# A sorted mixture of experts: four neighbouring rows for a partition in DRAM, row loads and stores from ScalarE's queue, and routing of later quarters among the tiles

## The chip, the cores and the metric

The kernel runs on one core of a Trainium2 chip. Five engines work beside each other, each through its own instructions in order: TensorE (PE, with its weight loads shown as PEld), VectorE (DVE), ScalarE (ACT), GpSimd (POOL) and SyncE (SP), which here only issues DMAs. They meet through semaphores. The metric is the time of one execution on the device in microseconds (us); the kernel before takes 1182.12 us, the median of three runs (1179.58 to 1186.35).

## The reference

The program is a stack of four blocks on 2048 tokens of 128 numbers, each added to its input after a layer norm: attention, a mixture of 16 experts, four Mamba layers, and a second mixture of 8 experts. The change touches the second mixture alone:

```
n = layer_norm(x, g1, be1);  x = x + n + (n @ mix_w + mix_b)
res = x;  n = layer_norm(x, g2, be2);  flat = n.reshape(-1, 128)
probs = softmax(flat @ router_w)                    # 8 experts
topw, topi = top_k(probs, 2)
h = silu(einsum('td,edf->tef', flat, w1) + b1)      # 128 -> 512
y = einsum('tef,efd->ted', h, w2) + b2              # 512 -> 128
out = sum over the two chosen experts of topw * y;  x = res + out
```

## The kernel before

All four blocks are written out by hand, each engine's instructions in one list. Up to about 935 us the attention, the first mixture and the recurrence run. The second mixture (class `Routed`) does not compute all experts for all tokens: it sorts the tokens by expert.

The 2048 tokens are four *quarters* of 512. They are routed in three *groups*: quarter 0, quarters 1 and 2 together, quarter 3. For a group the kernel chooses two experts for each token ("choose"), counts on PE how many tokens each expert has ("rank"), and works out on DVE a row number for each token and choice ("dispatch", `vector_dispatch`, from L1114). POOL then copies each token's normalised row with indirect DMAs to that row of a DRAM tensor `sorted_x` (`pool_scatter`, L1167), eight for a quarter. There every stretch of 128 rows, a *tile*, belongs to one expert. A group of one quarter has 15 tiles, the group of two has 23: 53 in all.

The tiles of a group are then computed one by one. For tile j, SP loads the expert's weights (514 KB, `sp_slot`, L974) into one of four slots, PE multiplies the rows with the first matrix (L1055), ACT applies silu (`act_hidden`, L1073), and PE multiplies with the second matrix (L1064), one tile behind. Rows come in *bunches* of four tiles: SP loads a bunch (`sp_rows`, L981; `f_x_rows<-sorted_x`), PE transposes it (L1046), DVE scales it into `f_xT` (L1096); when four tiles are done DVE copies the results (L1110) and SP stores them (`sp_store`, L989; `sorted_y<-y_rows`). In DRAM row 128 t + p is what partition p holds of tile t, so a bunch of four tiles is, for each partition, four separate pieces of 512 bytes. Bunches 0 and 1 of a group are loaded once the group's scatter has landed; the later ones stand on SP between the weight loads, as do the stores, and SP waits at a store until DVE has copied the results. At the end POOL gathers each token's two result rows ("fetch", L1178), and DVE adds them with their gates ("combine", L1186), normalises ("after", "last") and SP writes the output.

What comes ahead of the tiles for a quarter is a string of *pieces* that hand over from engine to engine: "residual" (statistics on DVE, a power on POOL, L460), "add" (normalise on DVE, add on POOL, L1386), "twice" (statistics, power of both, POOL L480), "both" (two normalised copies on DVE, L486 and L489; a bias on POOL, L1397), "turn" (transpose on PE, scale on ACT), "mix" (PE, L1262), "into" (add and statistics on DVE, power on POOL), "rows" (normalise, DVE L465), "norm", "logits", "centre" (with an exponential on ACT), "choose", "gates", "bias". Four lists set their order on every engine at once: OPENING and pieces named in `mixtures_and_recurrence` stand beside the last steps of the recurrence, ENDING after it and ahead of the first tile, AMONG behind the tile (g, j) that is named, CLOSING after the last tile. An engine takes its part of each piece in this order, whatever it waits for.

Of the kernel before, what the change touches and what calls it, by code (L numbers as in the profile page):

```python
# [9 lines left out]
U32 = mybir.dt.uint32  # L10
# [874 lines left out]
class Routed(Experts):  # L885
# [5 lines left out]
    def tiles(g):  # L891
# [6 lines left out]
    AMONG = {(0, 0): (("norm", 2),), (0, 1): (("turn", 3),), (0, 2): (("logits", 2),), (0, 3): (("centre", 2),), (0, 4): (("choose", 2),),  # L898
             (0, 5): (("rank", 1),), (0, 6): (("dispatch", 1),), (0, 7): (("mix", 3),), (0, 8): (("gates", 2),), (0, 9): (("into", 3),),
             (0, 10): (("bias", 2),), (0, 11): (("rows", 3),), (0, 13): (("norm", 3),),  # L900
             (1, 0): (("logits", 3),), (1, 1): (("centre", 3),), (1, 2): (("choose", 3),), (1, 4): (("rank", 2),), (1, 5): (("dispatch", 2),),
             (1, 6): (("gates", 3),), (1, 7): (("fetch", 0),), (1, 8): (("bias", 3),), (1, 16): (("combine", 0),), (1, 17): (("after", 0),),
             (1, 19): (("last", 0),),
             (2, 2): (("fetch", 1),), (2, 3): (("fetch", 2),), (2, 9): (("combine", 1),), (2, 10): (("after", 1),), (2, 12): (("last", 1), ("combine", 2)),
             (2, 13): (("after", 2),)}
    CLOSING = (("last", 2), ("fetch", 3), ("combine", 3), ("after", 3), ("last", 3))
    OPENING = (("turn", 0), ("mix", 0), ("norm", 0), ("logits", 0), ("turn", 1))

    def __init__(self, mem, *args, **named):
# [30 lines left out]
        mem.places, mem.expert_of = carve(4, 8).bitcast(U32), carve(3, 32).bitcast(U32)  # L940
        self.xT, self.x_rows = mem.f_xT[:], mem.f_rows[:]
# [170 lines left out]
    def vector_dispatch(self, v, g):  # L1112
# [5 lines left out]
        tiles, ends, begins, places, places_sum, held = (small[:, i, :] for i in range(6))  # L1118
        large = mem.d_large
# [37 lines left out]
    def pool_scatter(self, gp, g):  # L1157
# [4 lines left out]
        if g == 0:  # L1162
            gp.wait_ge(mem.filled, 48)
# [45 lines left out]
def experts_after_mamba(mem, before, norms, x_all, xm, x2, w, at, b1, cols_ready, y_rows, out, out_done, x_done):  # L1209
# [9 lines left out]
    def sync(sp):  # L1219
# [3 lines left out]
        for g in range(3):  # L1223
# [65 lines left out]
    def scalar(a):  # L1289
# [11 lines left out]
        def tile(g, j):  # L1301
            if (g, j) == (0, 0):
                a.wait_ge(x_done, 32)
            if j < ex.tiles(g):
                ex.act_hidden(a, g, j)

        return Parts(piece=piece, tile=tile)

    def vector(v):
        link = chain(v, steps_ready)  # L1310

        def opening():
            link(v.memset(mem.ones_square, 1.0))
# [1185 lines left out]
```

## Time and profile before

| | |
|---|---|
| median of three runs | 1182.12 us |
| the profiled execution: its time, its span | 1180.35 us, 1178.6 us |
| PE, PEld busy | 86%, 73% of the span |
| DVE, ACT, POOL busy | 63%, 53%, 41% of the span |
| DMA | 60.86 MB, 53928 packets, of them 43856 under 2 KB |
| weight loads of the sorted tiles | 53 of 514.0 KB |
| row loads, row stores | 14 and 14, of 256.0 KB or 192.0 KB |

The span is cut into 40 slices of 29.5 us on the page. PE stands at 9 tenths or more in nearly all of them up to slice 30 and falls to 4 to 8 in the last nine, the sorted mixture; there the DMA, idle through the recurrence, comes up to 4 to 8 tenths. A difference of engine busy time therefore tells little: what the sorted mixture is worth is read from its own stretch, 935 to 1179 us, by asking what each first matmul of a tile waited for.

### The profile page before, as it was taken

How to read it: one execution, taken by the hardware profiler on the slowest of the kernel's cores; microseconds unless marked ns; L12 is line 12 of the kernel's file. 1: busy time of each engine (PE TensorE's matmuls, PEld its weight loads, DVE VectorE, ACT ScalarE, POOL GpSimd, SP SyncE). 2: the span in 40 equal slices, each digit the busy share in tenths (PEclk: the TensorE clock that was granted, in tenths of full speed). 3: DMA queues.
4: the chain of work that ended last, by engine and by line, in shares of the span. 5: the costliest groups of instructions: out<-in, count | busy, mean ns of one | idle time of the engine just before them, and what ended most of it. 6: DMA issues, size and time to landing. Idle time of an engine off the chain costs nothing.

```text
span 1178.6 us, 21942 instructions
## 1 busy us (share of the span) xinstructions
PE 1015.1 (86%) x7527; PEld 860.8 (73%) x7527; DVE 739.8 (63%) x2160; ACT 627.2 (53%) x1368; POOL 482.9 (41%) x511
## 2 busy tenths in 40 slices
PE   4899999994899999999999999999997648587670
PEld 4677777773899999997788878878875538487570
DVE  3777777763265636546888888888888764133033
ACT  3588877880253534455666766776663105244230
POOL 4455555553041411233463564554344341414323
PEclk9899999997899999999999999999999558979885
DMA  3950000002010000000000010000000024758672
GB/s 97 198 124 0 0 0 0 0 1 83 17 46 1 2 1 28 1 28 1 1 28 1 1 28 1 2 1 1 1 1 1 13 95 145 217 155 269 193 220 60
DMA packets 53928, 60.86 MB, mean 52 GB/s; under 512 B 6568, under 2 KB 43856, under 8 KB 53840
## 3 DMA queue, kind: packets, MB, share of 16 engines
q1 hardware_dynamic: 51792, 55.52, 17.0%
q0 software_dynamic: 2048, 4.20, 1.1%
q8 instruction: 51, 0.84, 0.3%
q14 instruction: 37, 0.30, 0.1%
HBM read 49.60 MB, written 14.30 MB: 54 GB/s over the span
## 4 chain that ended last, share of the span: by engine, by line
PE 44%; DVE 10%; ACT 7%; issue 5%; DMA 5%; POOL 4%; SPq 1%; POOLq 0%; DVEq 0%; ACTq 0%
PE ps L603 10%; DMA f_x_rows<-sorted_x 3%; PE ps L1665 3%; PE ps L593 3%; PE ps L761 3%; PE ps L595 3%; PE ps L594 2%; PE ps L1055 2%; PE ps L1667 2%; PE ps L1666 2%; DVE m_M L1872 2%; POOL sorted_x L1167 2%; PE ps L1641 2%; PE ps L1064 2%; PE ps L1714 1%
## 5 line engine op out<-in xcount | busy, mean ns | idle before, releaser
L302 POOL TENSOR_TENSOR probs<-probs,rden 128x1024 f32<-128x1024 f32 x64 | 121.3, 1896 | 111.4 <-DVE rden L279 111.4
L633 ACT ACTIVATE tokens_b<-ps,cols 128x512 f32<-128x512 f32 x128 | 81.1, 684 | 117.8 <-PE ps L595 117.8
L707 DVE SCALAR_TENSOR_TENSOR tokens_a<-ps,gates,tokens_a 128x128 f32<-128x128 f32 x256 | 72.0, 344 | 111.1 <-PE ps L603 110.6
L603 PEld LDWEIGHTS ps<-W,tokens_b 128*128 128x128 f32 x1024 | 124.1, 192 | 5.1
L228 ACT ACTIVATE probs<-ps,nm 128x256 f32<-128x256 f32 x256 | 118.4, 482 | 11.9 <-DVE nm L271 11.9
L603 PE MATMUL ps<-W,tokens_b 128*128 128x128 f32 x1024 | 124.6, 275 | 0.0
L460 POOL TENSOR_TENSOR norm<-norm,neg_half 128x4 f32<-128x4 f32 x28 | 28.7, 1024 | 212.9 <-DVE norm L456 212.9
L1073 ACT ACTIVATE f_hid<-ps,f_w 128x128 f32<-128x128 f32 x212 | 60.4, 370 | 95.9 <-PE ps L1055 95.8
L221 ACT COPY probsT<-ps 128x1024 f32<-128x1024 f32 x64 | 64.8, 1013 | 44.8 <-PE ps L194 42.3
L271 DVE TENSOR_REDUCE nm<-ps 128x4 f32<-128x1024 f32 x64 | 78.3, 1224 | 4.6 <-PE ps L186 3.1
L1665 PE MATMUL ps<-m_xh,m_Wh 128*128 128x512 f32 x192 | 78.9, 411 | 2.7 <-issue 2.5
L1055 PE MATMUL ps<-f_xT,f_w 128*128 128x128 f32 x424 | 65.2, 302 | 13.8 <-DMA f_w<-packed 8.2
L1667 PE MATMUL ps<-m_xl,m_Wh 128*128 128x512 f32 x192 | 75.9, 396 | 0.0
L1666 PE MATMUL ps<-m_xh,m_Wl 128*128 128x512 f32 x192 | 75.9, 395 | 0.0
L1872 DVE TENSOR_TENSOR_SCAN m_M<-ps,limit 128x1024 f32<-128x1024 f32 x32 | 73.1, 2285 | 0.9 <-PE ps L1609 0.4
L1055 PEld LDWEIGHTS ps<-f_xT,f_w 128*128 128x128 f32 x424 | 58.6, 214 | 18.0 <-DMA f_w<-packed 11.4
L194 PE MATMUL ps<-ident,probs 128*128 128x128 f32 x512 | 70.2, 280 | 1.0 <-ACT probsT L221 1.0
L205 PE MATMUL ps<-probsT,stage_a 128*64 128x256 f32 x512 | 69.4, 392 | 0.6 <-DVE heads_out L260 0.6
L194 PEld LDWEIGHTS ps<-ident,probs 128*128 128x128 f32 x512 | 55.2, 141 | 10.5 <-issue 2.5
L1855 ACT ACTIVATE m_sq<-m_y 128x512 f32<-128x512 f32 x32 | 20.2, 632 | 78.3 <-DVE m_y L1959 78.3
L1064 PE MATMUL ps<-f_w,f_hid 128*128 128x128 f32 x424 | 58.5, 283 | 1.5 <-ACT f_hid L1073 1.3
L593 PE MATMUL ps<-high,W1h 128*128 128x512 f32 x128 | 56.3, 440 | 0.0
(296 smaller groups left out, 2673.0 us busy)
## 6 DMA issues: line engine op xcount, KB each, us to landing
f_w<-packed SPq DMA_DIRECT2D x53, 514.0 KB, 4.8
packed<-in_L_ffn_w_dram SPq DMA_DIRECT2D x16, 256.0 KB, 10.6
W<-in_L_ffn_w_dram SPq DMA_DIRECT2D x32, 128.0 KB, 2.4
m_cw<-in_L_attn_conv_w_dram SPq DMA_DIRECT2D x4, 768.0 KB, 4.0
f_x_rows<-sorted_x SPq DMA_DIRECT2D x11, 256.0 KB, 5.6
sorted_y<-y_rows SPq DMA_DIRECT2D x11, 256.0 KB, 5.3
sorted_x<-rows SPq DMA_DIRECT2D x2, 960.0 KB, 8.8
sorted_x<-rows SPq DMA_DIRECT2D x1, 1472.0 KB, 11.4
```

The lines of the kernel that those rows point to most:

```text
L194: last = pe.transpose(T[:, tt, h, :], pr[:, j3 % 4, h, tt * P:(tt + 1) * P], ident[:])
L228: last = a.activation(pr[:, j % 4, h, :], S[:, j % 2, i, :], ACT.Exp, bias=nm[:, j % 2, i:i + 1], accum_out=den[:, j % 4, h:h + 1])
L302: g.tensor_tensor(slot, slot, rden[:, j1 % 4, :].rearrange("p (w o) -> p w o", o=1).broadcast_to([P, W, 256]), ALU.mult).then_inc(s["n_rea ...
L593: pe.matmul(out, mem.W1h[:, n, half], mem.xh[:, q % 2, :], start=True, stop=False)
L603: last = pe.matmul(self.Y[:, j % 2, t * P:(t + 1) * P], self.hidden[:, j % 2, h, t * P:(t + 1) * P], mem.W2[:, unit, h, :], start=(h == 0) ...
L633: last = a.activation(self.hidden[:, k % 2, h, :], self.H[:, (k + self.flip) % 2, h, :], self.func, bias=self.bias_of(n, h))
L1055: last = pe.matmul(self.ps[:, u % 2, c * P:(c + 1) * P], self.slot[u % 4][:, c * P:(c + 1) * P], self.xT[:, n % 2, (j % 4) * P:(j % 4 + 1) ...
L1064: last = pe.matmul(self.ps[:, 4 + n % 2, (j % 4) * P:(j % 4 + 1) * P], self.hid[:, u % 4, c, :], self.slot[u % 4][:, 512 + c * P:512 + (c ...
L1665: pe.matmul(out, wh, xh[:, :, t], start=(k == 0), stop=False)
L1666: pe.matmul(out, wl, xh[:, :, t], start=False, stop=False)
L1667: last = pe.matmul(out, wh, xl[:, :, t], start=False, stop=(k == len(terms) - 1))
L1872: v.tensor_tensor_scan(m.M[:, par, :], decay, mem.limit[:].rearrange("p k t -> p (k t)"), RESET, ALU.add, ALU.max).then_inc(s["scan_ready" ...
```

## The change

Three things change together.

1. **Rows in DRAM.** The row number is permuted within each bunch of 512 rows: tile t, partition p goes to row 4 p + t instead of 128 t + p. A partition's four tiles are neighbours, one piece of 2048 bytes. DVE works the number out with integer operations on bits, in place of two subtractions; the constants for it are five small memsets in the recurrence's first step. The DRAM tensors are rounded up to whole bunches, and the places of `sorted_y` that no store reaches are zeroed at the start of the program.
2. **Queues.** The later row loads (bunch 2 and on) and all row stores are issued by ACT between its silu steps, not by SP between the weight loads.
3. **Order.** "both 1", "residual 2", "add 2" and "turn 1" leave the last steps of the recurrence, and a large part of ENDING moves among the tiles of group 0. The rank and dispatch of quarters 1 and 2 stand behind tile 11 of group 0, before behind tiles 5 and 6. At the end, combine 2 stands one tile earlier.

```diff
-    ENDING = (("rank", 0), ("dispatch", 0), ("mix", 1), ("gates", 0), ("twice", 2), ("into", 1), ("both", 2), ("bias", 0),
-              ("rows", 1), ("norm", 1), ("turn", 2), ("residual", 3), ("logits", 1), ("centre", 1), ("add", 3), ("mix", 2),
-              ("choose", 1), ("twice", 3), ("into", 2), ("both", 3), ("gates", 1), ("bias", 1), ("rows", 2))
...
-             (0, 5): (("rank", 1),), (0, 6): (("dispatch", 1),), (0, 7): (("mix", 3),), (0, 8): (("gates", 2),), (0, 9): (("into", 3),),
...
+    ENDING = (("rank", 0), ("dispatch", 0), ("both", 1), ("gates", 0), ("residual", 2), ("bias", 0), ("turn", 1), ("add", 2), ("mix", 1),
+              ("residual", 3), ("twice", 2), ("into", 1), ("add", 3), ("rows", 1), ("both", 2))
+    AMONG = {(0, 0): (("norm", 1),), (0, 1): (("turn", 2),), (0, 2): (("logits", 1), ("mix", 2)), (0, 3): (("centre", 1),),
+             (0, 4): (("into", 2),), (0, 5): (("choose", 1),), (0, 6): (("rows", 2), ("twice", 3)), (0, 7): (("norm", 2), ("gates", 1)),
+             (0, 8): (("logits", 2),), (0, 9): (("centre", 2), ("bias", 1)), (0, 10): (("choose", 2),), (0, 11): (("rank", 1), ("dispatch", 1)),
...
+    def in_bunch(self, rows, b, size):
+
+        return rows[512 * b:512 * b + 512, :].rearrange("(p t) d -> p t d", t=4)[:, 0:size // P, :]
...
-        link(v.tensor_scalar(of_rows[:, :, 0, :], by_quarter(places), -1.0, None, ALU.add))
-        link(v.tensor_scalar(of_rows[:, :, 1, :], by_quarter(held), -1.0, None, ALU.add))
...
+        link(v.tensor_scalar(whole, places[:, 0:2 * n], -1.0, None, ALU.add))
+        link(v.tensor_tensor(part, whole, ones_127, ALU.bitwise_and))
+        link(v.tensor_tensor(part, part, two, ALU.logical_shift_left))
+        link(v.tensor_tensor(other, whole, seven, ALU.logical_shift_right))
...
-                if j % 4 == 1 and j // 4 + 2 < ex.bunches(g):
-                    ex.sp_rows(sp, g, j // 4 + 2)
-                if j % 4 == 3 or j == ex.tiles(g) - 1:
-                    ex.sp_store(sp, y_rows, g, j // 4)
...
             if j < ex.tiles(g):
                 ex.act_hidden(a, g, j)
+            if j % 4 == 1 and j // 4 + 2 < ex.bunches(g):
+                ex.rows_load(a, g, j // 4 + 2)
+            if j % 4 == 2 and j > 4:
+                ex.rows_store(a, y_rows, g, j // 4 - 1)
+            if j == ex.tiles(g):
+                ex.rows_store(a, y_rows, g, ex.bunches(g) - 1)
```

How the instructions stand, at three places. POOL from the scatter of group 0 to the scatter of group 1, before (L1167 is an indirect DMA, L480 and L460 the powers, L1397 the bias of "both", L1386 the add of "add"; `f_near` and `stage_a` hold the rows of the quarters):

```order
L1167 DMA sorted_x<-f_near,f_spare 1920x128 x8
L480 TENSOR_TENSOR norm<-norm,neg_half 128x4x2
L460 TENSOR_TENSOR norm<-norm,neg_half 128x4
L1397 TENSOR_TENSOR tokens_b<-tokens_b,mix_b 128x512
L460 TENSOR_TENSOR norm<-norm,neg_half 128x4
L1386 TENSOR_TENSOR x_all<-x_all,tokens_a 128x512
L480 TENSOR_TENSOR norm<-norm,neg_half 128x4x2
L460 TENSOR_TENSOR norm<-norm,neg_half 128x4
L1397 TENSOR_TENSOR tokens_b<-tokens_b,mix_b 128x512
L1167 DMA sorted_x<-f_near,f_spare 2944x128 x8
```

The same stretch of POOL now (the scatter is L1180, the bias L1414, the add L1403):

```order
L1180 DMA sorted_x<-f_near,f_spare 2048x128 x8
L1414 TENSOR_TENSOR tokens_b<-tokens_b,mix_b 128x512
L460 TENSOR_TENSOR norm<-norm,neg_half 128x4
L1403 TENSOR_TENSOR x_all<-x_all,tokens_a 128x512
L460 TENSOR_TENSOR norm<-norm,neg_half 128x4
L480 TENSOR_TENSOR norm<-norm,neg_half 128x4x2
L460 TENSOR_TENSOR norm<-norm,neg_half 128x4
L1403 TENSOR_TENSOR x_all<-x_all,tokens_a 128x512
L1414 TENSOR_TENSOR tokens_b<-tokens_b,mix_b 128x512
L460 TENSOR_TENSOR norm<-norm,neg_half 128x4
L480 TENSOR_TENSOR norm<-norm,neg_half 128x4x2
L1180 DMA sorted_x<-f_near,f_spare 3072x128 x8
```

Between the two scatters POOL has ten instructions where it had eight: the bias of "both 1" and the power and add of "residual 2" and "add 2" now stand behind the first scatter, and the bias of "both 3" behind the second. The last two powers of the list ("into 2", "twice 3") belong to tiles 4 and 6.

DVE in dispatch 0, from the masked keys to the row numbers, before:

```order
L1139 TENSOR_TENSOR f_spare<-f_spare 128x32
L1140 TENSOR_REDUCE f_spare<-f_spare 128x4
L1141 TENSOR_REDUCE f_spare<-f_spare 128x4
L1142 TENSOR_TENSOR f_spare<-f_spare 128x4
L1143 TENSOR_SCALAR f_spare<-f_spare 128x4
L1144 TENSOR_SCALAR f_spare<-f_spare 128x4
```

And now:

```order
L1146 TENSOR_TENSOR f_spare<-f_spare 128x32
L1147 TENSOR_REDUCE f_spare<-f_spare 128x4
L1148 TENSOR_REDUCE f_spare<-f_spare 128x4
L1149 TENSOR_TENSOR f_spare<-f_spare 128x4
L1150 TENSOR_SCALAR f_spare_too<-f_spare 128x8
L1151 TENSOR_TENSOR f_spare_too<-f_spare_too 128x8
L1152 TENSOR_TENSOR f_spare_too<-f_spare_too 128x8
L1153 TENSOR_TENSOR f_spare_too<-f_spare_too 128x8
L1154 TENSOR_TENSOR f_spare_too<-f_spare_too 128x8
L1155 TENSOR_TENSOR f_spare_too<-f_spare_too 128x8
L1156 TENSOR_TENSOR f_spare_too<-f_spare_too 128x8
L1157 TENSOR_TENSOR f_spare<-f_spare_too 128x8
```

Two instructions became eight, in one dependent string ahead of the scatter.

ACT over the first tiles of group 0, before (L1073 is silu, L1082 the scaling of "turn" and "norm", L618 the exponential of "centre"; a table load stands at each change of function):

```order
L1073 ACT_TABLE_LOAD
L1073 ACTIVATE f_hid<-ps,f_w 128x128 x4
L1082 ACTIVATE nT<-ps,cols 128x512
L1073 ACTIVATE f_hid<-ps,f_w 128x128 x4
L1082 ACTIVATE nT<-ps,cols 128x512
L1073 ACTIVATE f_hid<-ps,f_w 128x128 x8
L618 ACT_TABLE_LOAD
L618 ACTIVATE r_exp<-r_exp 128x32
L1073 ACT_TABLE_LOAD
L1073 ACTIVATE f_hid<-ps,f_w 128x128 x20
```

And now (silu is L1080, the scaling L1089, the row load L990, the row store L996):

```order
L1080 ACT_TABLE_LOAD
L1080 ACTIVATE f_hid<-ps,f_w 128x128 x4
L1089 ACTIVATE nT<-ps,cols 128x512
L1080 ACTIVATE f_hid<-ps,f_w 128x128 x4
L990 DMA f_x_rows<-sorted_x 128x512
L1089 ACTIVATE nT<-ps,cols 128x512
L1080 ACTIVATE f_hid<-ps,f_w 128x128 x8
L618 ACT_TABLE_LOAD
L618 ACTIVATE r_exp<-r_exp 128x32
L1080 ACT_TABLE_LOAD
L1080 ACTIVATE f_hid<-ps,f_w 128x128 x8
L990 DMA f_x_rows<-sorted_x 128x384
```

The DMAs stand behind the silu steps of tiles 1 and 5, and the exponential seen here is quarter 1's, which before came ahead of the first tile.

## Rows read from the trace of the kernel before

**Rows 1.** Windows: busy us of PE, PEld, DVE, ACT, POOL; clock, DMA share, GB/s
```profile
935.00:974.70 39.70, 15.45 (x64) 12.38 (x63) 26.43 (x119) 2.93 (x5) 18.14 (x16) 0.50 0.24 80
1034.80:1098.50 63.70, 54.87 (x423) 52.25 (x423) 19.56 (x71) 29.55 (x96) 17.70 (x18) 0.93 0.75 223
```

**Rows 2.** Waits from 900 us on: us in total, times, longest us
```profile
PE ps L1046 <- DMA f_x_rows<-sorted_x: 25.3, 8, 7.9
```

**Rows 3.** Timeline, end of the recurrence: start, us, engine, line, what
```profile
908.60 1.10 DVE L486 TENSOR_SCALAR f_near<-x_all,norm 128x128 f32<-128x128 f32 x4
...
922.49 1.09 PE L996 MATMUL ps<-ident,f_near 128*128 128x128 f32 x4
```

**Rows 4.** Timeline of DVE and POOL, scatter of group 0 and what follows
```profile
938.15 0.17 DVE L1144 TENSOR_SCALAR f_spare<-f_spare 128x4 uint32<-128x4 f32 x1
...
938.68 1.22 POOL L1167 DMA_INDIRECT sorted_x<-f_near,f_spare  x1 [4.01 <-DVEq L1145]
...
948.79 1.69 POOL L480 TENSOR_TENSOR norm<-norm,neg_half 128x8 f32<-128x8 f32 x1
950.45 1.02 POOL L460 TENSOR_TENSOR norm<-norm,neg_half 128x4 f32<-128x4 f32 x1
...
962.27 1.26 POOL L1386 TENSOR_TENSOR x_all<-x_all,tokens_a 128x512 f32<-128x512 f32 x1 [4.70 <-DVE tokens_a L465]
```

**Rows 5.** Timeline of DVE and PE, the last pieces ahead of the first tile
```profile
968.15 0.87 DVE L451 BATCH_NORM_STATS2 norm<-tokens_b 128x6 f32<-128x128 f32 x4
...
969.55 1.11 DVE L486 TENSOR_SCALAR stage_a<-x_all,norm 128x128 f32<-128x128 f32 x4
...
972.51 1.38 DVE L465 TENSOR_SCALAR stage_a<-tokens_b,norm 128x128 f32<-128x128 f32 x4 [0.22 <-DVE tokens_a L1353]
...
974.75 2.05 PE L1055 MATMUL ps<-f_xT,f_w 128*128 128x128 f32 x8 [3.46 <-DVE f_xT L1096]
```

**Rows 6.** Timeline, group 0's tiles to the start of group 1
```profile
950.15 0.93 SPq L981 DMA_DIRECT2D f_x_rows<-sorted_x  x2
...
985.74 1.28 ACT L618 ACT_TABLE_LOAD   x1
...
990.76 0.33 PE L1033 MATMUL ps<-f_spare,upto 128*128 128x64 f32 x2
...
997.62 1.06 POOL L1167 DMA_INDIRECT sorted_x<-f_near,f_spare  x1 [24.58 <-DVEq L1145]
...
1026.88 1.14 SPq L981 DMA_DIRECT2D f_x_rows<-sorted_x  x2
...
1034.86 2.05 PE L1055 MATMUL ps<-f_xT,f_w 128*128 128x128 f32 x8 [0.95 <-issue]
```

**Rows 7.** Row loads by tile: issue ns and landing us, min/median/max
```profile
L981 SPq DMA_DIRECT2D f_x_rows<-sorted_x x14: 382/433/1393, 950.2 to 1131.2; - x14
...
DMA to landing us min/median/max: 2.9/5.3/6.6
```

**Rows 8.** Windows: tiles 4 to 22 of group 1; row loads alone; weights and scatter
```profile
1047.30:1095.00 47.70, 39.70 (x333) 37.55 (x331) 15.80 (x52) 21.00 (x73) 17.70 (x18) 1.00 0.88 264
951.00:954.00 3.00, 0.00 (x0) 0.00 (x0) 2.78 (x9) 0.00 (x0) 1.51 (x2) 0.50 0.61 178
943.00:948.00 5.00, 2.04 (x8) 1.77 (x8) 1.43 (x9) 0.00 (x0) 3.78 (x5) 0.50 1.01 368
```

**Rows 9.** Timeline, start of group 2 and a wait for rows in it
```profile
1099.71 0.43 SPq L989 DMA_DIRECT2D sorted_y<-y_rows  x1
...
1123.05 1.11 PE L1046 MATMUL ps<-ident,f_x_rows 128*128 128x128 f32 x4 [2.98 <-DMA f_x_rows<-sorted_x]
```

**Rows 10.** Timeline, the end: last matmul, copy of its results, last fetch
```profile
1150.23 1.16 PE L1064 MATMUL ps<-f_w,f_hid 128*128 128x128 f32 x8 [0.34 <-ACT f_hid L1073]
...
1151.56 0.56 DVE L1110 COPY y_rows<-ps 128x384 f32<-128x384 f32 x1
...
1155.41 1.01 POOL L1178 DMA_INDIRECT f_got<-sorted_y,f_spare  x1 [0.16 <-issue]
```

More of the change, by code:

```diff
@@ new lines @@
+    ENDING = (("rank", 0), ("dispatch", 0), ("both", 1), ("gates", 0), ("residual", 2), ("bias", 0), ("turn", 1), ("add", 2), ("mix", 1),
[3 more added lines that the diff above has]
+             (0, 8): (("logits", 2),), (0, 9): (("centre", 2), ("bias", 1)), (0, 10): (("choose", 2),), (0, 11): (("rank", 1), ("dispatch", 1)),
+             (0, 12): (("gates", 2), ("both", 3)), (0, 13): (("bias", 2),), (0, 14): (("turn", 3),),
+             (1, 0): (("mix", 3),), (1, 2): (("into", 3),), (1, 3): (("rows", 3),), (1, 4): (("norm", 3),), (1, 5): (("logits", 3),),
+             (1, 6): (("centre", 3),), (1, 7): (("choose", 3),), (1, 8): (("rank", 2), ("dispatch", 2)), (1, 9): (("gates", 3),),
+             (1, 10): (("bias", 3), ("fetch", 0)), (1, 17): (("combine", 0),), (1, 18): (("after", 0),), (1, 20): (("last", 0),),
+             (2, 1): (("fetch", 1),), (2, 2): (("fetch", 2),), (2, 8): (("combine", 1),), (2, 9): (("after", 1),),
+             (2, 11): (("last", 1), ("combine", 2)), (2, 13): (("after", 2),)}
@@ L906 @@
     CLOSING = (("last", 2), ("fetch", 3), ("combine", 3), ("after", 3), ("last", 3))
-    OPENING = (("turn", 0), ("mix", 0), ("norm", 0), ("logits", 0), ("turn", 1))
+    OPENING = (("turn", 0), ("mix", 0), ("norm", 0), ("logits", 0))
     def __init__(self, mem, *args, **named):
@@ L1089, in vector_xT @@
     def vector_xT(self, v, g, b):
-        n, of = self.first_bunch(g) + b, self.bunch(g, b)
-        size = of.stop - of.start
+        n, size = self.first_bunch(g) + b, self.bunch(g, b)
         v.wait_ge(self.x_mm, n + 1)
@@ L1118, in vector_dispatch @@
         tiles, ends, begins, places, places_sum, held = (small[:, i, :] for i in range(6))
+        whole, part, other = (mem.d_whole[:, i, 0:2 * n] for i in range(3))
+        ones_127, two, seven, three, upper = (mem.d_bits[:, i, 0:2 * n] for i in range(5))
         large = mem.d_large
@@ L2160, in beside @@
                     second.piece("logits", 0)
-                    second.piece("turn", 1)
             for M in range(16):
@@ L2189, in beside @@
                     second.piece("centre", 0)
-                    second.piece("turn", 1)
             for M in range(16):
@@ L2215, in beside @@
                     second.piece("twice", M - 14)
-                if (M, p, place) in ((14, 0, 1), (15, 0, 1)):
-                    second.piece("both", M - 14)
+                if (M, p, place) == (14, 0, 1):
+                    second.piece("both", 0)
                 if (M, p, place) == (15, 0, 1):
@@ L2223, in beside @@
                     second.piece("centre", 0)
-                    second.piece("residual", 2)
                 if (M, p, place) == (15, 1, 2):
                     second.piece("choose", 0)
-                    second.piece("add", 2)
             for M in range(16):
@@ L2254, in beside @@
                     second.piece("into", 0)
-                if (M, p, place) == (15, 1, 1):
-                    second.piece("both", 1)
-                if (M, p, place) == (15, 1, 2):
-                    second.piece("residual", 2)
             for M in range(16):
@@ L2264, in _ @@
             middle.last_root()
-            second.piece("add", 2)
             two.ex.run(g, second.tile, second.piece)
```

74 lines of the change are left out of this document (38 added, 36 removed).

## The prediction, made before the changed kernel ran

> **What bounds the kernel now.** I read the page's slices first: TensorE is the bound until the recurrence ends, and after that no engine is. The busy times by stretch say the same of the two places that the change touches [rows 1]. From 935 to 974.7 us, ahead of the first sorted tile, PE works 15.45 of 39.70 us, DVE 26.43 and POOL 18.14: a string of pieces that hand over from engine to engine. In group 1's tiles PE works 54.87 of 63.70 us and the DMA engines 0.75 of the time, so neither is full. Then the list of waits: PE's largest in this stretch is for row loads, 25.3 us in 8 waits, the longest 7.9 [rows 2]. Last the timeline, where I looked at each first matmul of a group and asked what came last before it. For group 0 it is the string of pieces (first matmul at 974.75 [rows 5]; its rows were asked for at 950.15 [rows 6]). For group 1 it is a row load issued at 1026.88, with the matmul at 1034.86 [rows 6]. For group 2 again a row load, behind a store on SP at 1099.71 [rows 9].
>
> **The end of the recurrence.** "both 1" leaves DVE there: the row at 908.60 shows 1.10 us for one of its two copies, and the second is as long, 2.1 together less their overlap, so about 2.0 [rows 3]. "turn 1" leaves PE: 1.09 us [rows 3]. Both lie on the chain there, DVE's first and PE's after it; "residual 2" and "add 2" lay in DVE's waits. So dispatch 0 begins up to 3.1 us earlier, and at least 0, if another engine is next. I take 3.1. The five memsets in the recurrence's first step are linked; at 0.17 us and a hop each (the smallest DVE step [rows 4]) they cost up to 1 us or, beside PE, nothing: I take 0.5.
>
> **The row numbers.** Two instructions become eight, in a string ahead of the scatter. Six more at 0.17 us [rows 4], and a semaphore hop that I estimate at 0.03, make 1.2 us for each dispatch. The integer operations themselves are not in the trace. If one took as long as a reduction over a hundred elements it would be 0.3, so 1.8 in all; if two overlapped, 1.0. The first scatter then starts at 938.68 − 3.1 + 1.2 = 936.8. Eight indirect DMAs hold POOL for 948.79 − 938.68 = 10.1 us [rows 4], so POOL is free at 946.9.
>
> **The string ahead of the first tile.** What is left of it begins with POOL and goes: bias of "both 1" 1.26 (the shape of the add in rows 4), power 1.02, normalise of "add 2" 1.11, POOL's add 1.26 [rows 4, 5]; statistics of "twice 2" 1.40 (969.55 − 968.15), "into 1" with an add of about 0.7 and statistics 1.40, its power 1.02, "rows 1" 1.38, "both 2" 2.0, and 0.9 to the first matmul (974.75 less the end of the last normalise at 973.89) [rows 5]. The sum is 13.5 us, with eight hops of 0.1 some 14.2. Before, the same way took 974.75 − 948.79 = 26.0. The first tile comes at 946.9 + 14.2 = 961.1, or 13.7 us earlier. Its rows are there by then: asked for 1.4 us after the scatter [rows 4, 6], and landed within 6.6 [rows 7].
>
> **Twelve tiles to the second dispatch.** Most of this gain is given back, because rank 1 stands behind tile 11, not 5. Before, six tiles with pieces took 990.76 − 974.75 = 16.0 us [rows 5, 6], 2.67 a tile. Twelve at that pace take 32.0. This pace includes one change of ACT's function for "centre 2" (1.28 us a load, two loads [rows 6]); now there are two such, one per six tiles as before. At three places PE now waits inside a tile, each for about one step of 0.8 to 1.4 us: "mix 2" for "centre 1", "norm 2" for "rows 2", "gates 1" for the scaling of "norm 2". I add 3.0. Rank 1 starts at 961.1 + 35.0 = 996.1. From there to the scatter's first DMA it is 997.62 − 990.76 = 6.9, with the longer dispatch 8.1; sixteen DMAs take 20.2 (twice rows 4); the lag to the row load is 1.4; a row load with nothing beside it lands in 2.9 [rows 7]; transposes 1.1 [rows 9] and the 0.9 above. Group 1's first matmul comes at 996.1 + 34.6 = 1030.7, against 1034.86: 4.2 us gained. The last three tiles of group 0 lie under the scatter. The bounds: at 2.2 us a tile and no waits, 13 gained; at 3.3, some 3 lost.
>
> **Row loads and stores from ACT.** In group 1 eighteen tiles start in 47.70 us, 2.65 each, with the DMA engines 0.88 busy [rows 8]. Of the 25.3 us of waits for rows [rows 2], two of about 7.9 are starts of groups and stay; some 9.5 lie inside groups, 2.98 of it in one [rows 9]. ACT issues a row load after its silu step, not behind the second matmul, a weight load and perhaps a store on SP. Nor does the load then stand in SP's queue behind weights. The larger pieces help too. Two row loads alone kept the engines busy 0.61 × 3.0 us, 0.92 for one of 256 KB; weights and scatter moved 368 GB/s at full share, which would be 0.71 [rows 8]. That is 0.2 us less for each of 28 transfers, 5 us of DMA time at the most. On the other side ACT loses issue time, 0.43 us each [rows 7], in gaps it spends waiting for PE (it works 29.55 of 63.70 us [rows 1]); if that cover is gone, 22 of them cost 9.5. The gain lies between −3 (weights wait for what rows no longer do) and 14.5 (both in full). I take 8, near the waits for rows, half in group 1 and half in group 2. SP's store ahead of group 2's rows goes too: 0.4 [rows 9].
>
> The Trainium skill, in "DMA: Bandwidth & Descriptors" under "Issuing engines are not separate DMA queues", says that DMAs from several engines run on the same 16 DMA engines and that issuing from more than one saves only the issuing time. Its section "Queues, rings and completion order" says that SP and ACT each own a ring on each engine, served in turn. By the first these 8 us would shrink to little; by the second a row load need not wait for weights ahead of it. No row here shows ACT issuing a DMA.
>
> **The end.** The last second matmul ends at 1151.39, its copy at 1152.12, the last fetch starts at 1155.41 [rows 10]. With combine 2 and "after 2" earlier on DVE, "last 2" follows that copy at once, and POOL's add ahead of the fetch is done sooner: 0.8 gained. The store's landing then holds it.
>
> **Sum.** 4.2 + 8.0 + 0.4 + 0.8 − 0.5 = 12.9 us off the profiled execution's 1180.35, 1167.4. The median of three lies 1.8 above that execution, so I predict 1169.
>
> **Rivals.**
> *The same engines, the same pace.* The DMA share of 0.88 [rows 8] is near enough to full that rows only change places with weights; the 8 us go: 1177. For it: the share. Against: 2.98 us in which PE waits for rows alone [rows 9].
> *The second scatter comes late.* At 3.3 us a tile group 1 starts 3 us later than before, not 4.2 earlier: 1176. For it: more handovers in each tile. Against: PE's own work in the tiles is unchanged.
> *ACT becomes the bound, and it is slower.* Its DMA issues stand ahead of the next silu, and PE's second matmul waits for that. SP's issue took 0.43 us in the middle and 1.39 at most [rows 7]. If ACT's 22 cost 0.9 each on the path, the pace gains nothing and 20 us are added: 1169 + 8 + 20 = 1197; at 1.39 it is 1208. It decides from about 0.6 each, where 13 us eat up the gain. For it: PE is one tile behind ACT throughout. Against: ACT is idle more than half of group 1.
> *More is gained.* The waits for rows go in full and tiles 0 to 11 run at 2.4: 6.5 + 3 more, 1159.
>
> **How the numbers follow.** Forecast 0.48 (its own range 1163 to 1175), same pace 0.17, late scatter 0.13, ACT 0.10, more 0.12. A measurement of this kernel can tell about 0.5% from no change, so faster begins below 1176.2 and slower above 1188.0. Faster: nearly all of the forecast (0.46), the last case, and a share of the two that lie at the border (0.07 and 0.05): 0.70. Slower: ACT and a little of the late scatter, 0.11. Same: 0.19. The range for 8 in 10 reaches from 1158 (the last case) to 1181 (both border cases with some us to spare); what is left out is mostly ACT's.
>
> **What would show it.** First sorted matmul near 961, group 1's near 1031, PE idle for some 20 us before that. Waits of PE for row loads inside groups down to a third, those for weights somewhat up. Packets down by about 10000. An ACT issue shorter than 0.5 us. I am wrong if rank 1 starts after 1000, if PE's second matmuls wait for silu behind ACT's DMA issues, or if tiles keep 2.65 us with no wait for rows left.

## The result and the profile after

The changed kernel takes 1173.55 us (median of 7 runs, 1171.52 to 1175.49), the kernel before beside it 1180.6 (7 runs): a ratio of 0.9934, 95% interval 0.9912 to 0.9956. It is faster by 0.66%, inside the range and 4.5 us above the forecast of 1169. The profiled execution took 1171.52 us (span 1169.8), against 1180.35 (span 1178.6) before: 8.8 us less.

The stages first, on the timeline of the changed kernel (start, us, engine, line; L1062 is the first matmul of a tile, L1040 the first matmul of "rank", L1180 a scatter, L990 a row load, L1053 the transposes of rows, L1191 a fetch):

```profile
934.35 1.22 POOL L1180 DMA_INDIRECT sorted_x<-f_near,f_spare  x1 [6.39 <-DVEq L1158]
...
959.19 1.19 PE L1062 MATMUL ps<-f_xT,f_w 128*128 128x128 f32 x4 [8.75 <-DVE f_xT L1102]
...
995.41 0.33 PE L1040 MATMUL ps<-f_spare,upto 128*128 128x64 f32 x2
...
1003.74 1.06 POOL L1180 DMA_INDIRECT sorted_x<-f_near,f_spare  x1 [17.55 <-DVEq L1158]
...
1025.05 0.81 SPq L990 DMA_DIRECT2D f_x_rows<-sorted_x  x2
1027.90 1.12 PE L1053 MATMUL ps<-ident,f_x_rows 128*128 128x128 f32 x4 [18.38 <-DMA f_x_rows<-sorted_x]
1029.97 1.41 PE L1062 MATMUL ps<-f_xT,f_w 128*128 128x128 f32 x5 [0.95 <-issue]
...
1101.72 1.62 PE L1062 MATMUL ps<-f_xT,f_w 128*128 128x128 f32 x6 [0.95 <-issue]
...
1142.20 1.16 PE L1071 MATMUL ps<-f_w,f_hid 128*128 128x128 f32 x8 [0.34 <-ACT f_hid L1080]
...
1146.57 1.01 POOL L1191 DMA_INDIRECT f_got<-sorted_y,f_spare  x1 [0.26 <-issue]
```

Against [rows 4 to 6, 9, 10]: the first tile comes 15.6 us earlier, rank 1 is 4.7 us later, group 1 starts 4.9 us earlier. From there to the end of its last second matmul (1092.43, before 1098.59) it takes 62.5 us, before 63.7: 1.3 gained. The way to group 2 is 9.3 instead of 10.0, group 2 itself (to 1143.36, before 1151.39) 41.6 instead of 42.8, and the first of the last fetches starts 3.2 us after the last matmul, not 4.0. The sum: 4.9 + 1.3 + 0.7 + 1.2 + 0.8 = 8.9.

Not all of this is the change's. The recurrence's first scan on DVE, ahead of every piece that the change moves, already comes 1.5 us earlier (before, then now):

```profile
553.88 2.29 DVE L1872 TENSOR_TENSOR_SCAN m_M<-ps,limit 128x1024 f32<-128x1024 f32 x1 [0.40 <-PE ps L1609]
```

```profile
552.40 2.29 DVE L1889 TENSOR_TENSOR_SCAN m_M<-ps,limit 128x1024 f32<-128x1024 f32 x1 [0.40 <-PE ps L1626]
```

In the profiles of the other kernels, most with the same beginning, it comes anywhere from 552.2 to 557.4. So about 3.4 of the 4.9 us at group 1's start belong to the change, and some 7.3 of the 8.8 in all, near the 7.1 between the medians. The stages of the tiles vary as well: a second profile of the changed kernel (e11 below) has 62.6 us for group 1 and 39.5 for group 2.

The windows of tiles 4 to 22 of group 1 (columns as in [rows 1]) show nearly the pace of before, 48.2 us for 18 tiles, 2.68 each against 2.65 [rows 8]:

```profile
1040.70:1088.90 48.20, 41.25 (x344) 38.98 (x344) 19.80 (x76) 24.73 (x77) 17.22 (x18) 1.00 0.83 263
```

That is the sum of two opposite effects. The new order puts pieces of quarter 3 ("norm 3", "logits 3") among these tiles, so that PE works 41.25 us there instead of 39.70. The same tiles take longer where the order is new and SP still issues the rows, in e1 (order alone, 2.81 us each) and in e2 (order and layout, 2.84 each), which are told below:

```profile
1043.50:1094.10 50.60, 41.38 (x344) 38.91 (x344) 18.21 (x68) 24.56 (x77) 16.39 (x17) 1.00 0.81 248
```

```profile
1041.10:1092.30 51.20, 41.47 (x344) 39.01 (x345) 19.94 (x76) 24.21 (x76) 17.42 (x18) 1.00 0.79 251
```

In these profiles the order costs the 18 tiles about 3 us, and ACT's queue gives about 3 us back.

PE's waits for loads in this stretch of the changed kernel (total us, times, longest):

```profile
PE ps L1062 <- DMA f_w<-packed: 7.5, 10, 1.4
```

and the same list of the kernel before, 1047.3 to 1095:

```profile
PE ps L1046 <- DMA f_x_rows<-sorted_x: 4.9, 3, 2.1
...
PE ps L1055 <- DMA f_w<-packed: 3.0, 6, 0.8
```

7.9 us in all before, 7.5 now. From 900 us on, the list of the changed kernel answers to [rows 2]:

```profile
PE ps L1053 <- DMA f_x_rows<-sorted_x: 32.1, 3, 18.4
...
PE ps L1062 <- DMA f_w<-packed: 13.8, 18, 2.3
```

Three waits for rows, each the start of a group: none is left inside one. In group 1's tiles the sum of all waits is about that of before, but the order alone had already brought waits for weights in: e2 has 7.1 us of them there and 2.8 for rows, so those 2.8 for rows are about what ACT's queue took away. What a weight wait hangs on is seen on the timeline around one slot of the changed kernel (L985 is the load of a tile's weights, 514 KB; L1071 the second matmul):

```profile
1060.80 1.16 PE L1062 MATMUL ps<-f_xT,f_w 128*128 128x128 f32 x8
...
1063.59 1.06 PE L1071 MATMUL ps<-f_w,f_hid 128*128 128x128 f32 x8
...
1065.40 0.34 SPq L985 DMA_DIRECT2D f_w<-packed  x1
...
1071.39 1.16 PE L1062 MATMUL ps<-f_xT,f_w 128*128 128x128 f32 x8 [1.42 <-DMA f_w<-packed]
```

The tile of 1060.80 gives its slot back when its second matmul, a tile later, is done (1064.65). SP asks for the next weights 0.75 us after that, and the tile four later, which uses the slot, starts 6.0 us after the request. Four tiles take hold (3.9) + request (0.75) + the way from request to start (6.0): 10.6 us here, 2.65 a tile. Such a sum comes out for any slot, because the tile four later is its end; what speaks for a limit is that PE waits for the load at that end, as it does at 10 of the 18 tiles. Theory B below says that this cycle sets the pace; theory A says that the 16 DMA engines do (0.83 busy).

### The profile page after: what moved, and what is told of

It is laid out like the page before. It is cut to its first block, busy times and chain, and to the rows that moved or that the text cites. A ratio compares the mean times of both kernels' runs of the same rounds, so it can differ in the third digit from the quotient of the medians.

```text
span 1169.8 us, 21969 instructions
## 1 busy us (share of the span) xinstructions
PE 1006.7 (86%) x7527; PEld 853.8 (73%) x7527; DVE 741.3 (63%) x2183; ACT 629.9 (54%) x1370; POOL 482.5 (41%) x511
## 2 busy tenths in 40 slices
DMA packets 44759, 61.24 MB, mean 52 GB/s; under 512 B 6616, under 2 KB 31872, under 8 KB 44672
## 3 DMA queue, kind: packets, MB, share of 16 engines
q0 software_dynamic: 2048, 4.20, 1.2%
## 4 chain that ended last, share of the span: by engine, by line
PE 45%; DVE 9%; ACT 7%; issue 6%; DMA 5%; POOL 4%; SPq 1%; POOLq 0%; DVEq 0%; ACTq 0%
PE ps L603 10%; DMA f_w<-packed 4%; PE ps L1682 3%; PE ps L1062 3%; PE ps L593 3%; PE ps L761 3%; PE ps L595 3%; PE ps L594 2%; PE ps L1683 2%; PE ps L1684 2%; POOL sorted_x L1180 2%; PE ps L1071 2%; DVE m_M L1889 2%; PE ps L1658 2%; PE ps L1731 1%
## 5 line engine op out<-in xcount | busy, mean ns | idle before, releaser
L460 POOL TENSOR_TENSOR norm<-norm,neg_half 128x4 f32<-128x4 f32 x28 | 28.7, 1024 | 230.7 <-DVE norm L456 230.6
L1080 ACT ACTIVATE f_hid<-ps,f_w 128x128 f32<-128x128 f32 x212 | 60.4, 370 | 100.7 <-PE ps L1062 100.5
L1062 PE MATMUL ps<-f_xT,f_w 128*128 128x128 f32 x424 | 64.7, 300 | 24.7 <-DMA f_w<-packed 13.8
L1062 PEld LDWEIGHTS ps<-f_xT,f_w 128*128 128x128 f32 x424 | 57.1, 209 | 30.2 <-DMA f_w<-packed 18.0
L1071 PE MATMUL ps<-f_w,f_hid 128*128 128x128 f32 x424 | 58.2, 282 | 1.5 <-ACT f_hid L1080 1.5
L2075 POOL TENSOR_TENSOR tokens_b<-m_sq 128x256 f32<-128x256 f32 x32 | 23.8, 744 | 79.7 <-ACT m_sq L1872 78.4
```

Of the source, the lines that this page charges most:

```text
L1062: last = pe.matmul(self.ps[:, u % 2, c * P:(c + 1) * P], self.slot[u % 4][:, c * P:(c + 1) * P], self.xT[:, n % 2, (j % 4) * P:(j % 4 + 1) ...
L1071: last = pe.matmul(self.ps[:, 4 + n % 2, (j % 4) * P:(j % 4 + 1) * P], self.hid[:, u % 4, c, :], self.slot[u % 4][:, 512 + c * P:512 + (c ...
```

## The experiments

Medians of each kernel and, in brackets, the ratio to the kernel before, measured beside it, with its 95% interval (before: 1181.17, 1182.2, 1181.49 us). An interval is 5 to 8 us wide, so a difference of 2 to 4 us between two of these kernels is not clear of noise by the medians alone; where such a difference is used, the traces are given with it.

**e11_changed_again**, the changed kernel once more. 

> The changed kernel itself once more, so that the runs of this call stand beside it: 1173.5 us, 1171 to 1176.


Measured: 1172.0 us (0.9919, 0.9898 to 0.9941). With the first measurement the changed kernel stands at 1172 to 1173.5.

**e1_order_only**: the kernel before with ENDING, AMONG, OPENING and the pieces beside the recurrence of the change, and nothing else of it.

```diff
-    ENDING = (("rank", 0), ("dispatch", 0), ("mix", 1), ("gates", 0), ("twice", 2), ("into", 1), ("both", 2), ("bias", 0),
+    ENDING = (("rank", 0), ("dispatch", 0), ("both", 1), ("gates", 0), ("residual", 2), ("bias", 0), ("turn", 1), ("add", 2), ("mix", 1),
...
-    OPENING = (("turn", 0), ("mix", 0), ("norm", 0), ("logits", 0), ("turn", 1))
+    OPENING = (("turn", 0), ("mix", 0), ("norm", 0), ("logits", 0))
```

> The kernel before with the new order of pieces alone; row layout and SP's row DMAs stay as before. Theory A (the 16 DMA engines carry a fixed load and set the pace of tiles 4 to 22; layout and queue are worth nothing there): the whole gain is the order's, and two dispatches are 1.2 us shorter than in the changed kernel, so 1171 to 1173 us, with 2.65 us a tile in group 1 and PE still waiting some 9 us for rows inside groups. Theory B (a weight load can go out only after the second matmul of the tile that held its slot, and four slots allow no shorter tile; waits for rows were a second limit and took about 2.5 us): 1175 us. The forecast's own sum (8.0 us for queue and pieces): 1178 us.


Measured: 1174.2 us (0.9956, 0.9928 to 0.9984), nearest to theory B's 1175, but the interval (1172.7 to 1179.3 us) holds A's 1173 and the forecast's 1178 too: this run alone does not choose. By the medians the order alone gives most of the whole change's gain. Its profiled execution lay 4.5 us above its median, 3.5 of them already at the recurrence's first scan (557.35), so its tiles can be read: 2.81 us each in group 1, as shown above.

**e2_rows_from_sp**: the changed kernel with SP's calls back at their places, ACT's taken out.

```diff
+                if j % 4 == 1 and j // 4 + 2 < ex.bunches(g):
+                    ex.rows_load(sp, g, j // 4 + 2)
+                if j % 4 == 3 or j == ex.tiles(g) - 1:
+                    ex.rows_store(sp, y_rows, g, j // 4)
...
-            if j % 4 == 1 and j // 4 + 2 < ex.bunches(g):
-                ex.rows_load(a, g, j // 4 + 2)
...
```

> The changed kernel with row loads and stores issued by SP at their places of before, layout and order new. Theory A: the same time as the changed kernel within 1 us (1173 to 1174.5), waits of PE for weights fall by as much as those for rows rise. Theory B: rows wait behind weights again, 1175 to 1177. If ACT's DMA issues cost anything on the path, it is faster than the changed kernel: under 1172.


Measured: 1175.59 us (0.9957, 0.9937 to 0.9977), 2.0 to 3.6 us slower than the changed kernel, as B expected, though the intervals overlap. The traces agree: four waits for rows are back inside groups, 39.7 us in 7 waits against 32.1 in 3, and waits for weights fall from 13.8 to 10.4. Theory A had them fall by as much as those for rows rise; it is 3.4 against 7.6.

**e3_old_layout**: the changed kernel with the rows' old places; eight instructions of a dispatch are one again.

```diff
-        return rows[512 * b:512 * b + 512, :].rearrange("(p t) d -> p t d", t=4)[:, 0:size // P, :]
+        return rows[512 * b:512 * b + size, :].rearrange("(t p) d -> p t d", p=P)
...
-        link(v.tensor_scalar(whole, places[:, 0:2 * n], -1.0, None, ALU.add))
-        link(v.tensor_tensor(part, whole, ones_127, ALU.bitwise_and))
...
-        link(v.tensor_tensor(of_rows, by_quarter(part), by_quarter(whole), ALU.bitwise_or))
+        link(v.tensor_scalar(of_rows, by_quarter(places[:, 0:2 * n]), -1.0, None, ALU.add))
```

> The changed kernel with 512-byte pieces again and without the six integer instructions, ACT's queue and the order stay. Theory A: the pieces cost the DMA engines up to 0.2 us for each of 28 transfers, up to 5 us, and two dispatches give back 2.4: 1173 to 1176, with a tile of 2.75 us in group 1. Theory B: the engines have room, so only the dispatches count: 1171, group 1's tiles 2.68 us as in the changed kernel.


Measured: 1169.5 us (0.9897, 0.9866 to 0.9929), 2.5 to 4.0 us faster than the changed kernel; tiles of 2.64 us and a group 1 of 62.5 us as there. A's 1173 to 1176 lies above the interval. The engines had room, as in B, and the new layout costs its dispatches: from rank to first scatter 6.25 and 6.73 us here, 7.67 and 8.33 in the changed kernel, 3.0 in all. What the pieces save is in the queue lists of that stretch of group 1 (packets, MB, share of the 16 engines; q10 carries ACT's rows), the changed kernel and then this one:

```profile
q10 hardware_dynamic: 1008, 1.77, 10.5%
```

```profile
q10 hardware_dynamic: 3568, 1.77, 12.5%
```

The same bytes in 3.5 times the packets take 5.94 us of the engines' time (12.5% of 47.5) instead of 5.06: 0.13 us a transfer of 256 KB. The row-load issues (minimum, median and maximum in ns), here and in the changed kernel, against 0.433 us on SP [rows 7]:

```profile
L990 ACTq DMA_DIRECT2D f_x_rows<-sorted_x x6: 366/366/367, 1034.6 to 1117.5; - x6
```

```profile
L990 ACTq DMA_DIRECT2D f_x_rows<-sorted_x x6: 326/326/327, 1035.8 to 1116.1; - x6
```

The Trainium skill ("DMA: Bandwidth & Descriptors", Specifications) puts the least transfer for full rate at 512 bytes. Here pieces of 512 bytes come near the rate of those of 2048, not quite to it: 5.94 against 5.06 us for the same bytes.

**e4_two_loads**: the changed kernel with another `sp_slot`; silu and the second matmul wait for `w_in` too.

```diff
-        wait(sp, self.second_mm, u - 3)
+        wait(sp, self.first_mm, u - 3)
...
-        sp.dma_start(self.slot[u % 4], self.mem.packed[bass.ds(e, 1), :, :].rearrange("o p f -> (o p) f")).then_inc(self.slot_in[u % 4], 16)
+        of = self.mem.packed[bass.ds(e, 1), :, :].rearrange("o p f -> (o p) f")
+        sp.dma_start(self.slot[u % 4][:, 0:512], of[:, 0:512]).then_inc(self.slot_in[u % 4], 16)
+        wait(sp, self.second_mm, u - 3)
+        sp.dma_start(self.slot[u % 4][:, 512:1028], of[:, 512:1028]).then_inc(self.w_in[u % 4], 16)
```

> The changed kernel with each tile's weights in two loads: the first matrix's as soon as the first matmul of the tile four before is done, the second matrix's and the bias after its second matmul. The same bytes. Theory A: no change, 1172 to 1175, 2.68 us a tile, DMA share 0.83 as before. Theory B: the first matmul's weights come a tile sooner, 2.3 to 2.4 us a tile in group 1, 5 us off group 1 and 3 off group 2: 1164 to 1167, waits of PE for weights from 13.8 us to under 5.


Measured: 1159.94 us (0.9821, 0.9788 to 0.9855), 12 to 13.6 us faster than the changed kernel with the same bytes. Tiles 4 to 22 of group 1 take 2.45 us each, all of group 2 2.15 from start to start (2.72 in the changed kernel, 2.58 in e11's profile). Theory A falls: the engines carried more in the same stretch than in any kernel without the second load, as the window of 1043 to 1088 shows (DMA share 0.89, 285 GB/s; PE 40.83 of 45.00):

```profile
1043.00:1088.00 45.00, 40.83 (x351) 39.42 (x351) 16.68 (x63) 25.14 (x80) 15.34 (x16) 1.00 0.89 285
```

PE's waits for weights in it, where the changed kernel had 7.5:

```profile
PE ps L1065 <- DMA f_w<-packed: 2.4, 3, 1.4
```

The gain is more than B expected, most of it in group 2 (33.7 us; 41.6 and, in e11's profile, 39.5 for the changed kernel) and on the way to it (7.4 instead of 9.3); group 1 takes 57.7 instead of 62.5.

**e9_two_loads_late**, the control, against e4: both loads stand behind the wait for the second matmul.

```diff
-        wait(sp, self.first_mm, u - 3)
+        wait(sp, self.second_mm, u - 3)
...
-        wait(sp, self.second_mm, u - 3)
```

> The control for e4_two_loads: two weight loads a tile, but both only after the second matmul of the tile four before. If what counted there is that the first matrix is asked for a tile sooner (theory B), most of the 13.6 us is lost: 1168 to 1172, a few us better than the changed kernel at most, since the first matrix lands as the first half. If two transfers instead of one made the difference: 1160 to 1162.


Measured: 1167.52 us (0.9883, 0.9859 to 0.9906). About 4.5 us of e4's gain come from two transfers (the first matrix need not wait for the second: 3.5 us median landing), some 7.5 from asking for the first matrix ahead of the second matmul. Whether the two transfers gain by landing in halves alone was not separated.

**e6_two_loads_rows_from_sp**: the edits of e4 and e2 together. 

> The changed kernel with two weight loads a tile, row loads and stores from SP. If the slots hid the worth of ACT's queue, as theory B has it, the waits for rows inside groups come back in full here and it is 5 to 8 us slower than e4_two_loads: 1165 to 1168. If the queue is worth what e2_rows_from_sp showed, 2 us slower: 1162.


Measured: 1166.63 us (0.9866, 0.9843 to 0.9889), 6.7 us slower than e4 (5.7 if each is set against the kernel before beside it). With e2 this makes a square: ACT's queue is worth 2.0 to 3.6 us by the medians with one weight load a tile and 5.7 to 6.7 with two. Waits from 900 us on, this kernel and then e4:

```profile
PE ps L1056 <- DMA f_x_rows<-sorted_x: 38.7, 7, 18.1
...
PE ps L1065 <- DMA f_w<-packed: 1.2, 3, 0.5
```

```profile
PE ps L1056 <- DMA f_x_rows<-sorted_x: 29.5, 3, 18.3
...
PE ps L1065 <- DMA f_w<-packed: 4.1, 6, 1.4
```

Here PE waits for rows, four times inside groups, and hardly for weights: by these waits two limits stand behind each other, and lifting one shows the other. By the times alone, 2.0 to 3.6 against 5.7 to 6.7, this is not clear of noise. The Trainium skill ("DMA: Bandwidth & Descriptors", "Issuing engines are not separate DMA queues") says that a second issuing engine saves only the time it takes to issue. By that the queue would be worth little, as in e2; e6 shows more. A row load on SP stands behind SP's wait for a slot, and this wait is long beside the 0.43 us of an issue. From 1025 to 1130 us of e6, SP waits for second matmuls ahead of weight loads:

```profile
SPq L988 <- PE ps L1075: 21.7, 18, 3.4
```

The later row loads of group 1 are asked for 8.9, 18.8, 32.2 and 41.7 us after the group's first matmul in e6, and 5.8, 13.8, 26.0 and 35.3 us after it in e4. So ACT asks 3 to 6 us sooner, far more than the issuing saves.

**e5_two_loads_old_layout**: the edits of e4 and e3 together. 

> The changed kernel with two weight loads a tile, and with 512-byte row pieces and no integer instructions. With the limit of four slots lifted, what are large pieces worth? If as little as in e3_old_layout, it is 3 to 4 us faster than e4_two_loads: 1156 to 1157. If the DMA engines are near enough to full now (0.89 in group 1) that 28 transfers of small pieces tell, up to 0.2 us each, it is as slow as e4_two_loads or slower: 1160 to 1162.


Measured: 1156.43 us (0.9802, 0.9771 to 0.9833), 3.5 us faster than e4 by the medians, with intervals that overlap; group 1 takes 57.7 us in both. The large pieces gain nothing there that a trace shows.

**e7_early_rank**: the changed kernel with another AMONG in group 0.

```diff
-    AMONG = {(0, 0): (("norm", 1),), (0, 1): (("turn", 2),), (0, 2): (("logits", 1), ("mix", 2)), (0, 3): (("centre", 1),),
...
-             (0, 8): (("logits", 2),), (0, 9): (("centre", 2), ("bias", 1)), (0, 10): (("choose", 2),), (0, 11): (("rank", 1), ("dispatch", 1)),
...
+    AMONG = {(0, 0): (("norm", 1),), (0, 1): (("logits", 1), ("centre", 1), ("turn", 2)), (0, 2): (("mix", 2), ("into", 2)),
+             (0, 3): (("choose", 1), ("rows", 2)), (0, 4): (("norm", 2), ("twice", 3)), (0, 5): (("logits", 2), ("centre", 2)),
+             (0, 6): (("choose", 2),), (0, 7): (("rank", 1), ("dispatch", 1)),
...
```

> The changed kernel with another order in group 0: quarter 2's pieces stand in the first seven tiles, so rank 1 comes behind tile 7, not 11. Theory: group 1 starts 34.6 us after rank 1, whatever stands in between, and PE's 18.4 us of idle time before it is what the late rank costs; eight tiles at 3.1 us put rank 1 at about 984 and group 1 at 1018.5, 10 to 11 us earlier, 1163 us. Rival: the pieces hand over from engine to engine for as long as before, and tiles wait for them: rank 1 at 990, group 1 at 1025, 1168.5 us. Second rival: group 0's own tiles, which stand behind, end late (over 1017) and hold group 1's start: 1168 or more.


Measured: 1162.74 us (0.9844, 0.982 to 0.9867), 9.3 to 10.8 us faster than the changed kernel. Rank 1 starts at 985.05, group 1 at 1021.26. The lag between them is 36.2 us, 1.6 more than the changed kernel's 34.6; group 0's tiles do not hold it (they end at 1008.72). It lies between the last scatter DMA and the row load that waits for the scatter to land:

```profile
1012.30 0.95 POOL L1181 DMA_INDIRECT sorted_x<-stage_a,f_spare  x1 [0.31 <-issue]
...
1016.48 0.81 SPq L991 DMA_DIRECT2D f_x_rows<-sorted_x  x2
```

That is 4.2 us, in the changed kernel 2.3 (1022.77 to 1025.05). Over these stretches the DMA engines are 0.55 busy here and 0.17 there: the scatter now ends while group 1's weights and group 0's last results are on their way. That these delay its landing is argued, not tried.

**e8_all**: the edits of e3, e4 and e7 together. 

> Two weight loads a tile, 512-byte row pieces without the integer instructions, ACT's queue for the rows, and the order of e7_early_rank. If the gains add, e4_two_loads less 3 to 4 us less what e7_early_rank gains (5 to 10.5): 1145 to 1152. If group 0's tiles with shorter waits already fill the time, or group 1's load waits hold its start, less: 1154 to 1156.


Measured: 1145.42 us (0.9688, 0.9667 to 0.9709). The gains add. This is the kernel that beats both, by 3.1% and 2.3 to 2.4%. On its timeline (L1044 rank, L994 row load, L1057 transposes) the idle time ahead of group 1 is 8.72 us, not 18.38:

```profile
984.63 0.33 PE L1044 MATMUL ps<-f_spare,upto 128*128 128x64 f32 x2
...
1013.69 0.93 SPq L994 DMA_DIRECT2D f_x_rows<-sorted_x  x2
1016.56 1.11 PE L1057 MATMUL ps<-ident,f_x_rows 128*128 128x128 f32 x4 [8.72 <-DMA f_x_rows<-sorted_x]
1018.62 1.62 PE L1066 MATMUL ps<-f_xT,f_w 128*128 128x128 f32 x6 [0.95 <-issue]
```

**e10_all_earlier**: e8_all with another AMONG in group 0.

```diff
-    AMONG = {(0, 0): (("norm", 1),), (0, 1): (("logits", 1), ("centre", 1), ("turn", 2)), (0, 2): (("mix", 2), ("into", 2)),
...
-             (0, 6): (("choose", 2),), (0, 7): (("rank", 1), ("dispatch", 1)),
+    AMONG = {(0, 0): (("turn", 2),), (0, 1): (("mix", 2), ("norm", 1), ("into", 2)), (0, 2): (("logits", 1), ("centre", 1), ("rows", 2)),
+             (0, 3): (("norm", 2), ("choose", 1)), (0, 4): (("logits", 2), ("centre", 2), ("twice", 3)), (0, 5): (("choose", 2),),
+             (0, 6): (("rank", 1), ("dispatch", 1)),
```

> e8_all with rank 1 one tile earlier still (quarter 2's turn and mix ahead of quarter 1's norm). From turn 2 to rank 1 the trace of e8_all shows a string of 18 us, and turn 2 now comes 5 us sooner: rank 1 at 979 to 981, group 1 4 to 5 us earlier, 1141 us. Rival: that string was not the limit but PE's own work in those tiles (21.7 of 25.2 us there), then 1 us or nothing: 1144 to 1146.


Measured: 1149.44 us (0.972, 0.9696 to 0.9744), 4 us slower than e8: both expectations missed. Rank 1 did start 2.8 us sooner after the first tile (22.35 us, e8 25.16), but from rank to first scatter it took 9.77 us, not 6.73, and from the last scatter DMA to the row load 5.4, not 3.3. The first 3.0 us are PE's: its granted clock fell within rank. Windows before rank, in it and behind it (clock is the column after POOL's), e10:

```profile
977.00:983.20 6.20, 4.39 (x37) 4.03 (x37) 5.25 (x30) 4.70 (x11) 1.64 (x1) 1.00 0.70 207
983.20:986.30 3.10, 3.10 (x16) 3.10 (x17) 0.00 (x0) 0.00 (x0) 0.00 (x0) 0.56 0.80 249
986.30:989.70 3.40, 3.40 (x17) 3.40 (x18) 0.00 (x0) 0.00 (x0) 0.00 (x0) 0.50 0.01 2
```

and e8, where it stayed at 1.00 until rank was done and fell 0.9 us later (last row):

```profile
978.00:984.60 6.60, 5.48 (x49) 5.32 (x48) 3.87 (x21) 6.12 (x15) 1.64 (x1) 1.00 0.63 176
984.60:986.30 1.70, 1.70 (x18) 1.70 (x16) 0.00 (x0) 0.00 (x0) 0.00 (x0) 1.00 0.83 233
986.30:988.10 1.80, 1.80 (x18) 1.80 (x18) 0.00 (x0) 0.00 (x0) 0.00 (x0) 1.00 0.59 177
989.00:992.40 3.40, 3.40 (x19) 3.07 (x18) 2.65 (x13) 1.60 (x5) 1.04 (x1) 0.51 0.06 7
```

## Why the prediction was right or wrong, step by step

- **The end of the recurrence** (3.1 forecast) and **the row numbers** (1.2): from the same normalise on DVE (898.74 before, 897.26 now) to rank 0 it is 29.4 us instead of 33.5, 4.1 less; from rank 0 to the scatter 7.67 instead of 6.45, 1.2 more. Each integer instruction takes 0.17 us and starts 0.20 after the one ahead, as estimated. The memsets (0.5 forecast) left no mark behind the first scan: from it to that normalise it is 344.86 us in both kernels.
- **The string ahead of the first tile**: 24.8 us from first scatter to first tile, forecast 24.3.
- **Twelve tiles to the second dispatch**: 36.2 us, forecast 35.0; rank 1 at 995.4 (996.1), scatter 1 at 1003.7 (1004.2), group 1 at 1030.0 (1030.7). Group 1 starts 4.9 us earlier, forecast 4.2, by the way forecast; but 1.5 of the 4.9 were there before the change begins, and the 3.4 that are left are about the 4.2 with 1.0 more at the recurrence, 0.5 less in the string and 1.2 less in the tiles. That the two numbers lie so near is in part luck.
- **Row loads and stores from ACT**: the step that failed, 8.0 us forecast. Against the kernel before, groups 1 and 2 are 1.3 + 1.2 = 2.5 us shorter (1.1 + 3.3 in e11's profile); against e2, which has the order and the layout, ACT's queue is worth 2.0 to 3.6 us, and the layout loses 2.5 to 4.0 (e3). The waits for rows did go, as named, ACT's issues took 0.33 us each, and PE's waits for silu ahead of second matmuls stayed small (1.5 us from 900 us on, before 1.3). But 9.5 us of waits for rows were read as time to be had, without asking what is late next: the slot cycle of the weights was the next limit at nearly the same pace. The prediction had such a limit as its lower bound ("weights wait for what rows no longer do") and in its sign "tiles keep 2.65 us with no wait for rows left", which is what came; it took the value near the waits all the same. What the order's own pieces cost the tiles of group 1 (about 3 us for 18 tiles, e1 and e2) was put at nothing. The second part of the term, up to 5 us of DMA time for large pieces, was sized at 0.2 us a transfer (0.13 measured) and was worth nothing to the pace, so the two dispatches make the layout a loss.
- **SP's store ahead of group 2's rows**: 0.7, forecast 0.4. **The end**: 0.8, forecast 0.8.
- **The other signs**: packets fell by 9169 (53928 to 44759), forecast about 10000; PE's idle time ahead of group 1 is 18.4 us, forecast some 20.
- **The rivals**: "the same engines, the same pace" had the pace of the tiles right and the reason wrong: its 1177 lies 3.5 us from the measured time, the forecast 4.5. The engines were not full: e4 drew 285 GB/s from them where the changed kernel drew 263. ACT did not become the bound. The time fell inside the range because the range was wide, 1158 to 1181, and not because the largest term was right.

## What to carry to other kernels

A list of waits says who comes last, not what taking that wait away is worth: add up all waits for loads of the stretch and work out the cycle of the next one (hold, request, landing, over the number of slots) before booking a gain. Ask for each part of a buffer as soon as that part is free; here the same bytes in two requests were worth more than the whole change. Compare a stage with a kernel that differs in one thing: against the kernel before, a loss by the order hid the gain of the queue. Where an engine idles ahead of a stage, count back from that stage's start to the piece that releases it and move that piece, but look at the granted clock over that piece and at what else is on the DMA engines when its scatter lands.

## What the runs showed of the hardware that was not expected

- In e10 PE worked 4.39 of the 6.20 us ahead of rank, in e8 5.48 of 6.60. In e10 the granted clock then fell from 1.00 (2.4 GHz) to 0.50 (1.2 GHz) within rank itself, and rank took 6.5 us (983.20 to 989.73) instead of 3.5 (984.63 to 988.12): 3 us on the critical path. In e8 the clock fell too, but at 989.0, behind rank, where it cost only tiles of group 0. That PE's idle time decided when it fell was not tried.
- In group 2 of the changed kernel the clock was 0.50 for 3.4 us at the end of PE's longest wait for weights:

```profile
1123.79 2.07 PE L1062 MATMUL ps<-f_xT,f_w 128*128 128x128 f32 x8 [2.32 <-DMA f_w<-packed]
...
1123.70:1127.10 3.40, 3.31 (x15) 3.31 (x16) 0.00 (x0) 1.14 (x4) 0.00 (x0) 0.50 0.56 206
```

  In e11, the same kernel, PE waits as long there once (2.39 us), the clock stays at 1.00 over tiles 4 to 14, and the group is 2.1 us shorter. So this wait does not bring the fall each time, and some 2 us of a difference between two profiles can be the clock's.
- Four times the pieces (512 bytes instead of 2048) made an issue on ACT longer by 0.04 us only (0.366 against 0.326), and the same issue took 0.43 on SP before [rows 7].
